# The last column range taken block by block, an epilogue in parts of 3, 3, 1 and 1 blocks, and tile 0's table on GpSimd, in an 8-core graph attention layer

## The chip, the cores and the metric

The kernel runs on the 8 cores of one Trainium2 chip. Each core computes 1024 of the 8192 output rows, with no traffic between cores. The metric is the device time of the slowest core in microseconds (us). A core has TensorE (matmuls; PE in the profile, PEld its weight loads), VectorE (DVE), ScalarE (ACT), GpSimd (POOL) and SyncE (SP, which only issues DMAs here), each with its own instruction stream in program order; semaphores order them against each other.

## The reference

A graph attention layer with a dense 0/1 adjacency matrix (8192 x 8192, int32) and node features `x` (8192 x 128, f32), cut to what matters:

```python
Wh = h @ W_w.T
e = leaky_relu((Wh @ a1)[:, None] + (Wh @ a2)[None, :], 0.2)
alpha = softmax(where(adj == 0, -1e9, e), axis=1)
agg = alpha @ Wh
y = h + where(agg > 0, agg, expm1(agg))
out = (y - mean(y)) * rsqrt(var(y) + 1e-5) * gamma + beta   # per row
```

## The kernel before

A core owns 1024 rows, in 8 blocks of 128. The 8192 columns (neighbours) come in 64 tiles of 128. For tile t the kernel loads a 128 x 1024 piece of the transposed adjacency (columns on partitions, own rows along the free axis). VectorE makes the weights of a tile in one instruction (L625): the smaller of the adjacency word and the larger of a row factor `p` (PSUM, `p_one` or `p_two` by stage) and a column factor `g_cols`. TensorE multiplies, for each block b, the 128 x 128 weights of the tile by the tile's table (L307, `product(t, b)`) and adds to that block's sums in `acc`. The table is `x` scaled by the column factor `q_cols`, plus a 129th column with `q_cols` itself, which collects the denominator. ScalarE scales the tables (L476); those of the first 8 tiles go to `own_scaled`. The projection by W comes after the sum over neighbours, so it is done once per block, in the epilogue.

The 64 tiles fall in four stages (`STAGES`), at whose borders the running maximum can rise and ScalarE rescales `acc` (`rescale`, L470) part by part. Loads are issued by SP in one fixed order (`loads_of`); a tile's load waits until VectorE is done with the buffer 20 tiles back. The last 12 tiles (52 to 63, `ENDS`) are loaded in two column ranges (`SPANS`): first blocks 0 to 4 of all 12 tiles, then blocks 5 to 7 of all 12. VectorE makes their weights in that order, one instruction each (128 x 640, then 128 x 384), and counts them in `end_ready`.

The order of TensorE's work in the last 12 tiles is written by hand (L399 to L423). Within a range it takes the first tiles tile by tile (`end_tile`), and the last few block by block (`end_block`, `BY_BLOCK` = 3 tiles in the first range, 6 in the second), so that blocks finish one after another. The epilogue works on `PARTS` of 3, 2, 2 and 1 blocks, and each part owns one of the four banks of `acc`. For part k: ScalarE copies the sums out of PSUM (`take_sums`, L483); TensorE transposes them (`turn`, L362); ScalarE copies those back (`take_turned`, L490); TensorE multiplies by W (`project`, L374); ScalarE takes the exponential and the positive part, both scaled by the inverse denominator `rden` (L498, L504); VectorE makes `rden` (`invert`, L651 and L654), adds the pieces up (L660, L669), takes mean and variance (L677 to L688), then centres and scales (L694, L704); GpSimd makes the inverse deviation (L785); SP stores the part (L268). Parts 0 and 1 are turned and projected in `p_two`, part 2 in `p_one`, part 3 in `p_two`.

At the start, ScalarE makes for stage 0 in this order: the first half of `p`, the factors `g_cols` and `q_cols`, the denominators' column (`join_own`, L448), tile 0's table (`scale_tile(0)`), then the second half of `p` (`p_half(0, 1)`).

## Time and profile before

| | |
|---|---|
| median of 3 runs | 146.64 us (146.56 to 147.07) |
| the profiled execution | 148.37 us, its slowest core's span 145.7 us |
| spans of its 8 cores | 143.2 to 145.7 us; core 2 is the slowest |
| busy on core 2 | PE 129.9 us (89%), DVE 117.1 (80%), ACT 43.0 (30%), POOL 4.0 (3%) |
| moved by DMA on core 2 | 38.62 MB |

A row of a timeline gives the start, the length, the engine, the source line, what was written from what, how many records were merged, and in brackets how long the engine had been idle before and whose signal ended that. One `product` leaves two PE records, and so does one projection of a block; the transposition of a block leaves one. Neighbouring rows of an engine may overlap, since a row lasts until its results are out. Everything below is from core 2 unless another core is named.

### The profile page before, as it was taken

What the parts mean: (1) busy time and instruction counts of PE and PEld (TensorE: products, weight loads), DVE (VectorE), ACT (ScalarE), POOL (GpSimd) and SP (SyncE); (2) the same over time, 40 slices, a digit from 0 to 9 for tenths busy, and PEclk for the clock granted to TensorE, in tenths of its full rate; (3) what the DMA queues carried; (4) which work ended last, traced back from release to release, by engine and by line L of the source; (5) the groups of instructions that cost most, each with busy time, mean ns of one, the idle gap of its engine ahead of it and who ended that gap; (6) DMA issues with size and microseconds to landing.
All of it is one profiled execution on the core that took longest, in us unless ns stands there. A gap on an engine that the chain in (4) does not pass through costs nothing.

```text
span 145.7 us, 2935 instructions; the slowest of 8 cores (143.2 to 145.7 us)
## 1 busy us (share of the span) xinstructions
PE 129.9 (89%) x1091; PEld 123.3 (85%) x1091; DVE 117.1 (80%) x304; ACT 43.0 (30%) x142; POOL 4.0 (3%) x12
## 2 busy tenths in 40 slices
PE   4758999999999899999999999999999999949910
PEld 2435899999999799989899899999999999949800
DVE  0398999999699699978798997887867977768583
ACT  3117800046900026940000057960000000263340
POOL 3000000000000000000000000000000000002221
PEclk9999999999999999999999999999999999999995
DMA  6699999999999999999999999999999994000301
GB/s 97 127 300 303 358 322 319 331 342 313 334 324 322 316 318 338 335 337 303 331 349 328 345 278 321 350 322 339 332 314 300 343 310 144 16 0 2 88 0 54
DMA packets 14637, 38.62 MB, mean 265 GB/s; under 512 B 1568, under 2 KB 4384, under 8 KB 14624
## 3 DMA queue, kind: packets, MB, share of 16 engines
q1 hardware_dynamic: 14624, 38.45, 82.4%
q8 instruction: 8, 0.13, 0.3%
q14 instruction: 5, 0.04, 0.1%
HBM read 37.91 MB, written 0.52 MB: 264 GB/s over the span
## 4 chain that ended last, share of the span: by engine, by line
DMA 59%; SPq 20%; DVE 8%; PE 6%; issue 3%; ACT 2%; DVEq 0%; ACTq 0%
DMA adj_sb<-adj_flat 59%; SPq L251 9%; SPq L258 6%; DVE wgt L625 5%; SPq L238 5%; PE acc L307 5%; ACT work L498 1%; ACT agg L504 1%; DVE stats L677 1%; DVE agg L669 1%; DVE work L694 0%; PE p_one L374 0%; PE p_two L374 0%; PE p_two L362 0%; SPq L261 0%
## 5 line engine op out<-in xcount | busy, mean ns | idle before, releaser
L307 PE MATMUL acc<-x_sb,wgt 128*128 128x129 f32 x896 | 103.3, 276 | 1.5 <-DVE wgt L625 1.5
L307 PEld LDWEIGHTS acc<-x_sb,wgt 128*128 128x128 f32 x896 | 101.2, 192 | 3.1 <-DVE wgt L625 2.5
L625 DVE SCALAR_TENSOR_TENSOR wgt<-p_one,g_cols,adj_sb 128x1024 f32<-128x1024 f32 (+2 forms) x48 | 47.3, 1015 | 10.6 <-DMA adj_sb<-adj_flat 10.1
L625 DVE SCALAR_TENSOR_TENSOR wgt<-p_two,g_cols,adj_sb 128x1024 f32<-128x1024 f32 (+1 forms) x29 | 35.9, 1245 | 4.7 <-DMA adj_sb<-adj_flat 3.9
L476 ACT ACTIVATE x_sb<-x_sb,q_cols 128x128 f32<-128x128 f32 x56 | 17.2, 421 | 0.1
L307 PE MATMUL acc<-own_scaled,wgt 128*128 128x129 f32 x128 | 15.4, 278 | 0.8 <-DVE wgt L625 0.8
L307 PEld LDWEIGHTS acc<-own_scaled,wgt 128*128 128x128 f32 x128 | 14.7, 192 | 1.7 <-ACT own_scaled L476 0.9
L573 DVE CUSTOM_DVE_ANT_0 junk<-x_sb,work 128x128 f32<-128x128 f32 x64 | 14.6, 286 | 0.1
L442 ACT ACTIVATE g_cols<-gap 128x12 f32<-128x12 f32 (+2 forms) x4 | 0.8, 212 | 42.1 <-DVE gap L594 42.1
L483 ACT COPY sums<-acc 128x258 f32<-128x258 f32 (+2 forms) x4 | 1.5, 384 | 30.0 <-PE acc L307 30.0
L295 PE MATMUL acc<-zeros 128*128 128x387 bf16 x21 | 5.9, 421 | 1.9 <-POOL zeros L793 1.9
L470 ACT ACTIVATE acc<-acc,shrink 128x129 f32<-128x129 f32 x24 | 6.5, 358 | 3.0 <-PE acc L307 3.0
L785 POOL TENSOR_TENSOR rstd<-var_eps,minus_half 128x2 f32<-128x2 f32 (+2 forms) x4 | 2.9, 727 | 137.7 <-DVE var_eps L688 137.7
L560 DVE CUSTOM_DVE_ANT_0 junk<-x_sb,p_two 128x128 f32<-128x128 f32 x4 | 0.9, 285 | 6.2 <-DMA x_sb<-x_flat 6.2
L295 PEld LDWEIGHTS acc<-zeros 128*128 128x128 bf16 x21 | 2.5, 124 | 3.5 <-POOL zeros L793 1.9
L573 DVE DVE_READ_ACCUMULATOR2_ANT s_cols<- 128x1 f32 x64 | 5.3, 82 | 0.0
L435 ACT ACTIVATE p_two<-agg 128x512 f32<-128x512 f32 x4 | 2.4, 596 | 5.5 <-DVE agg L608 5.5
L435 ACT ACTIVATE p_one<-agg 128x512 f32<-128x512 f32 x4 | 2.4, 602 | 4.5 <-DVE agg L608 4.5
L608 DVE TENSOR_SCALAR agg<-si_sb,top 128x512 f32<-128x512 f32 x7 | 3.4, 479 | 0.0
L660 DVE SCALAR_TENSOR_TENSOR work<-work,x_sb 128x256 f32<-128x256 f32 (+2 forms) x4 | 1.7, 423 | 2.0 <-ACT work L498 2.0
L362 PE MATMUL p_two<-ident,sums 128*128 128x128 f32 x6 | 1.3, 300 | 2.1 <-ACT sums L483 2.1
L498 ACT ACTIVATE work<-p_two,rden 128x128 f32<-128x128 f32 x6 | 1.9, 365 | 4.3 <-DVE rden L654 2.3
(60 smaller groups left out, 46.7 us busy)
## 6 DMA issues: line engine op xcount, KB each, us to landing
adj_sb<-adj_flat SPq DMA_DIRECT2D x52, 512.0 KB, 17.7
x_sb<-x_flat SPq DMA_DIRECT2D x16, 258.0 KB, 16.4
adj_sb<-adj_flat SPq DMA_DIRECT2D x12, 320.0 KB, 16.0
adj_sb<-adj_flat SPq DMA_DIRECT2D x12, 192.0 KB, 11.5
out<-work SPq DMA_DIRECT2D x2, 128.0 KB, 1.8
out<-work SPq DMA_DIRECT2D x1, 192.0 KB, 2.1
aw_sb<-a_and_w SPq DMA_DIRECT2D x1, 65.0 KB, 2.1
wgb_sb<-w_t_and_rows SPq DMA_DIRECT2D x1, 65.0 KB, 7.0
```

Of the source, the lines that this page charges most:

```text
L238: sp.dma_start(x_sb[:, first:first + count, :].rearrange("p b k -> p (b k)"), rows).then_inc(x_loaded[n], 16)
L251: sp.dma_start(adj_sb[:, t % BUFS, :], piece(f"a{t}")).then_inc(adj_loaded[t % BUFS], 16)
L258: sp.dma_start(adj_sb[:, t % BUFS, span(c)], piece(f"{'bc'[c]}{t}")).then_inc(end_sem(t, c), 16)
L295: nc.tensor.matmul(acc[:, n % BANKS, 0:3 * DB], zeros[:, 0:P], zeros[:, :], start=True, stop=True, skip_group_check=True)
L307: return nc.tensor.matmul(acc_of(b), wgt[:, t % SLOTS, b * P:(b + 1) * P], table_of(t), start=False, stop=t == NT - 1, skip_group_check=True)
L435: nc.scalar.activation((p_two, p_one)[s % 2][:, halves(h)], rise[:, halves(h)], ACT.Exp, scale=SLOPE - 1.0).then_inc(p_ready, 1)
L470: nc.scalar.activation(acc_of(b), acc_of(b), ACT.Copy, scale=shrink[:, s, b:b + 1]).then_inc(rescaled, 1)
L476: nc.scalar.activation(table_of(t)[:, 0:D], x_sb[:, t, 0:D], ACT.Copy, scale=q_cols[:, t:t + 1]).then_inc(scaled, 1)
L498: nc.scalar.activation(work[:, b, :], blocks_of(k, proj_ps[k])[:, b - b0, :], ACT.Exp, scale=rden[:, b:b + 1]).then_inc(exp_ready, 1)
L573: ins = nc.vector.tensor_tensor_reduce(junk[:, n % 2, k, :], x_sb[:, t, 0:D], v2_row, 1.0, 0.0, ALU.mult, ALU.add, s_cols[:, t:t + 1])
L608: nc.vector.tensor_scalar(rise[:, halves(h)], si, top_of(s), 0.0, ALU.add, ALU.max).then_inc(rise_ready, 1)
L625: return nc.vector.scalar_tensor_tensor(out=wgt[:, t % SLOTS, part], in0=(p_two, p_one)[s % 2][:, part], scalar=g_cols[:, t:t + 1], in1=ad ...
```

## The change

Five things move.

1. `BY_BLOCK` is 4, and for the first range only: tiles 52 to 59 go tile by tile, tiles 60 to 63 block by block. The second range (blocks 5 to 7) goes wholly by block: all 12 tiles of block 5, then of block 6, then of block 7 (`late_block`). Only block 5 waits, product by product, for its weights.
2. `PARTS` become blocks 0-2, 3-5, 6 and 7, with the banks of `acc`, the steps of `rescale` and the stores along with them.
3. Part 1 is turned in `acc`'s bank 0 and projected in bank 1, whose sums have been copied out by then. The waits of `turn(1)` and `project(1)` on part 0's readers of `p_two` go away.
4. ScalarE's and VectorE's epilogue follow the new parts; VectorE inverts part 2 after `add_positive(1)` and part 3 after `add_positive(2)`.
5. Tile 0's table is made by GpSimd (`first_scaled`), not by ScalarE.

```diff
-BY_BLOCK = (3, 6)
+BY_BLOCK = 4
-PARTS = [(0, 3), (3, 5), (5, 7), (7, 8)]
+PARTS = [(0, 3), (3, 6), (6, 7), (7, 8)]
...
-        turn_ps = [(p_two, p_two, p_one, p_two)[k][:, 0:512] for k in range(len(PARTS))]
-        proj_ps = [(p_two, p_two, p_one, p_two)[k][:, 512:1024] for k in range(len(PARTS))]
+        turn_ps = [p_two[:, 0:512], acc[:, 0, :], p_one[:, 0:512], p_two[:, 0:512]]
+        proj_ps = [p_two[:, 512:1024], acc[:, 1, :], p_one[:, 512:1024], p_two[:, 512:1024]]
...
             def tile(t):
                 if t > 0:
                     pe.wait_ge(e_ready, t + 1)
-                pe.wait_ge(scaled, t + 1)
+                    pe.wait_ge(scaled, t)
+                else:
+                    pe.wait_ge(first_scaled, 1)
+                    pe.wait_ge(q_joined, 1)
...
+            def late_block(b, n0, n1):
+                for n in range(n0, n1):
+                    if b == SPANS[1][0]:
+
+                        pe.wait_ge(end_ready, ENDS + n + 1)
+                    mm = product(NT - ENDS + n, b)
+                if n1 == ENDS:
+                    mm.then_inc(block_done, 1)
...
             turn(0)
             end_block(4)
-            for t in range(NT - ENDS, NT - BY_BLOCK[1]):
-                end_tile(t, 1)
...
+            late_block(5, 0, 2)
+            project(0)
+            late_block(5, 2, ENDS)
+            late_block(6, 0, 3)
+            turn(1)
...
             p_half(0, 0)
             factors(0)
             join_own()
-            scale_tile(0)
             p_half(0, 1)
...
+            pool.wait_ge(x_loaded[0], 16)
+            pool.wait_ge(q_ready, 1)
+            nc.gpsimd.tensor_scalar(own_scaled[:, 0, 0:D], x_sb[:, 0, 0:D], q_cols[:, 0:1], None,
+                                    ALU.mult).then_inc(first_scaled, 1)
```

TensorE from behind the transposition of part 0 to the last transposition, before (L307 products, L362 `turn`, L374 `project`):

```order
L307 MATMUL acc<-x_sb,wgt 128x129 x6
L374 MATMUL p_two<-wgb_sb,num_t 128x128 x3
L307 MATMUL acc<-x_sb,wgt 128x129 x3
L362 MATMUL p_two<-ident,sums 128x128 x2
L307 MATMUL acc<-x_sb,wgt 128x129 x6
L374 MATMUL p_two<-wgb_sb,num_t 128x128 x2
L307 MATMUL acc<-x_sb,wgt 128x129 x21
L362 MATMUL p_one<-ident,sums 128x128 x2
L307 MATMUL acc<-x_sb,wgt 128x129 x3
L374 MATMUL p_one<-wgb_sb,num_t 128x128 x2
```

and the same stretch of TensorE now (L308 products, L373 `turn`, L385 `project`):

```order
L308 MATMUL acc<-x_sb,wgt 128x129 x6
L385 MATMUL p_two<-wgb_sb,num_t 128x128 x3
L308 MATMUL acc<-x_sb,wgt 128x129 x13
L373 MATMUL acc<-ident,sums 128x128 x3
L308 MATMUL acc<-x_sb,wgt 128x129 x4
L385 MATMUL acc<-wgb_sb,num_t 128x128 x3
L308 MATMUL acc<-x_sb,wgt 128x129 x9
L373 MATMUL p_one<-ident,sums 128x128
L308 MATMUL acc<-x_sb,wgt 128x129 x3
L385 MATMUL p_one<-wgb_sb,num_t 128x128
L308 MATMUL acc<-x_sb,wgt 128x129 x5
L373 MATMUL p_two<-ident,sums 128x128
```

The second `turn` moved from 3 products behind the first `project` to 13 behind it, and behind the last products of block 7 stands now one block's `turn` and `project` alone.

VectorE's last instructions before, from the centring of part 1 on (den and rden are `invert`, agg and work the sums, BN the mean and variance):

```order
L694 SCALAR_TENSOR_TENSOR work<-agg,mean_var,wide_sb 128x128 x2
L704 SCALAR_TENSOR_TENSOR work<-work,rstd,wide_sb 128x128 x2
L651 TENSOR_SCALAR den<-sums 128x2
L654 RECIPROCAL rden<-den 128x2
L651 TENSOR_SCALAR den<-sums 128x1
L654 RECIPROCAL rden<-den 128x1
L660 SCALAR_TENSOR_TENSOR work<-work,x_sb 128x256
L669 SCALAR_TENSOR_TENSOR agg<-agg,work 128x256
```

and VectorE now, from the centring of part 1 to the statistics of part 2:

```order
L691 SCALAR_TENSOR_TENSOR work<-agg,mean_var,wide_sb 128x128 x3
L701 SCALAR_TENSOR_TENSOR work<-work,rstd,wide_sb 128x128 x3
L657 SCALAR_TENSOR_TENSOR work<-work,x_sb 128x128
L666 SCALAR_TENSOR_TENSOR agg<-agg,work 128x128
L648 TENSOR_SCALAR den<-sums 128x1
L651 RECIPROCAL rden<-den 128x1
L674 BN_STATS stats<-agg 128x6
```

Part 3's inverse (the lower den and rden of one block) moved from ahead of part 2's additions to behind them.

## Rows read from the trace of the kernel before

**Rows 1.** Spans of the cores, the slowest one.

```profile
core 2: 145.7 us, clock 0.989
```

**Rows 2.** The page's 40 equal slices: busy tenths of the DMA engines.

```profile
DMA  6699999999999999999999999999999994000301
```

**Rows 3.** Timeline, PE: start, length, line, work, records, idle before.

```profile
80.82 43.59 PE L307 MATMUL acc<-x_sb,wgt 128*128 128x129 f32 x386 [0.34 <-DVE wgt L625]
...
124.31 0.55 PE L362 MATMUL p_two<-ident,sums 128*128 128x128 f32 x3
124.69 1.50 PE L307 MATMUL acc<-x_sb,wgt 128*128 128x129 f32 x12
...
129.63 0.44 PE L362 MATMUL p_two<-ident,sums 128*128 128x128 f32 x2 [2.09 <-ACT sums L483]
...
131.24 0.61 PE L374 MATMUL p_two<-wgb_sb,num_t 128*128 128x128 f32 x4
131.69 4.86 PE L307 MATMUL acc<-x_sb,wgt 128*128 128x129 f32 x42
...
136.62 0.83 PE L307 MATMUL acc<-x_sb,wgt 128*128 128x129 f32 x6
```

**Rows 4.** Timeline, ACT, in the epilogue.

```profile
123.78 0.48 ACT L483 COPY sums<-acc 128x387 f32<-128x387 f32 x1 [26.78 <-PE acc L307]
...
127.65 0.88 ACT L498 ACTIVATE work<-p_two,rden 128x128 f32<-128x128 f32 x3 [2.27 <-DVE rden L654]
...
129.16 0.41 ACT L483 COPY sums<-acc 128x258 f32<-128x258 f32 x1
...
139.00 0.28 ACT L490 COPY num_t<-p_two 128x128 f32<-128x128 f32 x1
139.87 0.37 ACT L498 ACTIVATE work<-p_two,rden 128x128 f32<-128x128 f32 x1 [0.58 <-PE p_two L374]
```

**Rows 5.** Timeline, DVE, from the last weights on.

```profile
124.55 2.72 DVE L625 SCALAR_TENSOR_TENSOR wgt<-p_one,g_cols,adj_sb 128x384 f32<-128x384 f32 x5 [1.25 <-DMA adj_sb<-adj_flat]
...
127.38 0.18 DVE L654 RECIPROCAL rden<-den 128x3 f32<-128x3 f32 x1
...
129.93 0.68 DVE L677 BATCH_NORM_STATS2 stats<-agg 128x6 f32<-128x128 f32 x3
...
140.46 0.28 DVE L660 SCALAR_TENSOR_TENSOR work<-work,x_sb 128x128 f32<-128x128 f32 x1
...
141.72 0.15 DVE L688 TENSOR_SCALAR var_eps<-mean_var 128x1 f32<-128x1 f32 x1
...
142.57 0.87 DVE L704 SCALAR_TENSOR_TENSOR work<-work,rstd,wide_sb 128x128 f32<-128x128 f32 x3
```

**Rows 6.** Timeline, POOL: one at the start, the first and last deviation.

```profile
1.18 0.29 POOL L790 TENSOR_SCALAR_AFFINE_SELECT ident<-ident 128x128 f32<-128x128 f32 x1 [0.24 <-POOL ident L788]
...
131.12 0.88 POOL L785 TENSOR_TENSOR rstd<-var_eps,minus_half 128x3 f32<-128x3 f32 x1 [129.23 <-DVE var_eps L688]
...
141.95 0.59 POOL L785 TENSOR_TENSOR rstd<-var_eps,minus_half 128x1 f32<-128x1 f32 x1 [0.62 <-DVE var_eps L688]
```

**Rows 7.** Timeline of core 3, PE, the same `turn(1)`.

```profile
128.26 0.44 PE L362 MATMUL p_two<-ident,sums 128*128 128x128 f32 x2 [1.34 <-ACT sums L483]
```

**Rows 8.** Timeline of the start, all engines, tile 0 and tile 1.

```profile
12.84 0.40 ACT L476 ACTIVATE own_scaled<-x_sb,q_cols 128x128 f32<-128x128 f32 x1
13.15 0.58 ACT L435 ACTIVATE p_two<-agg 128x512 f32<-128x512 f32 x1
...
13.41 2.33 PE L307 MATMUL acc<-own_scaled,wgt 128*128 128x129 f32 x16 [0.51 <-DVE wgt L625]
...
13.77 2.18 DVE L625 SCALAR_TENSOR_TENSOR wgt<-p_two,g_cols,adj_sb 128x512 f32<-128x512 f32 x2 [0.51 <-ACT p_two L435]
...
16.00 11.24 PE L307 MATMUL acc<-own_scaled,wgt 128*128 128x129 f32 x96 [0.27 <-DVE wgt L625]
```

**Rows 9.** Waits of core 2: who for whom, us in total, times, longest.

```profile
PE acc L307 <- DVE wgt L625: 2.3, 6, 0.5
```

More of the change, by code:

```diff
@@ L175, in gat_kernel @@
         rescaled = sem("rescaled")
+        first_scaled = sem("first_scaled")
         scaled = sem("scaled")
@@ L339, in tile, with end_block, end_tile @@
                 mm.then_inc(used, 1)
-            def end_block(b, n0=0, n1=None):
-                count = BY_BLOCK[0 if b < SPANS[0][1] else 1]
-                for n in range(n0, count if n1 is None else n1):
-                    mm = product(NT - count + n, b)
-                if n1 is None:
+            def end_block(b):
+                for t in range(NT - BY_BLOCK, NT):
+                    mm = product(t, b)
+                mm.then_inc(block_done, 1)
[5 more added lines that the diff above has]
+                if n1 == ENDS:
                     mm.then_inc(block_done, 1)
-            def end_tile(t, c):
-                pe.wait_ge(end_ready, c * ENDS + t - (NT - ENDS) + 1)
-                for b in range(*SPANS[c]):
+            def end_tile(t):
+                pe.wait_ge(end_ready, t - (NT - ENDS) + 1)
+                for b in range(*SPANS[0]):
                     product(t, b)
@@ L357, in turn @@
                 pe.wait_ge(sums_taken, k + 1)
-                if k in (1, 3):
-                    pe.wait_ge(num_t_ready, (k + 1) // 2)
+                if k == 3:
+                    pe.wait_ge(num_t_ready, 1)
                 for b in range(b0, b1):
@@ L369, in project @@
                 pe.wait_ge(tail_loaded, 16)
-                if k in (1, 3):
-                    pe.wait_ge(pos_ready, PARTS[k // 2][1])
+                if k == 3:
+                    pe.wait_ge(pos_ready, PARTS[0][1])
                 for b in range(b0, b1):
@@ L397, in _ @@
                 tile(t)
-            pe.wait_ge(scaled, NT)
-            for t in range(NT - ENDS, NT - BY_BLOCK[0]):
-                end_tile(t, 0)
+            pe.wait_ge(scaled, NT - 1)
+            for t in range(NT - ENDS, NT - BY_BLOCK):
+                end_tile(t)
             pe.wait_ge(end_ready, ENDS)
@@ L406, in _ @@
             end_block(4)
-            for t in range(NT - ENDS, NT - BY_BLOCK[1]):
-                end_tile(t, 1)
-                if t == NT - ENDS:
-                    project(0)
-                if t == NT - ENDS + 1:
-                    turn(1)
-                if t == NT - ENDS + 3:
-                    project(1)
-            pe.wait_ge(end_ready, 2 * ENDS)
-            end_block(5)
-            end_block(6)
-            end_block(7, 0, 3)
+            late_block(5, 0, 2)
[3 more added lines that the diff above has]
+            turn(1)
+            late_block(6, 3, 7)
+            project(1)
+            late_block(6, 7, ENDS)
+            late_block(7, 0, 4)
             turn(2)
-            end_block(7, 3)
+            late_block(7, 4, 7)
             project(2)
+            late_block(7, 7, ENDS)
             turn(3)
@@ L534, in _ @@
                     scale_tile(t)
-            take_sums(0)
-            take_turned(0)
-            exponential(0)
-            positive(0)
-            take_sums(1)
-            take_turned(1)
-            exponential(1)
-            positive(1)
-            take_sums(2)
-            take_turned(2)
-            take_sums(3)
-            exponential(2)
-            positive(2)
-            take_turned(3)
-            exponential(3)
-            positive(3)
+            for k in range(len(PARTS)):
+                take_sums(k)
+                take_turned(k)
+                exponential(k)
+                positive(k)
         @block.vector
@@ L748, in _ @@
                     end_tile(t, c)
-            dve.wait_ge(rows_ready, 1)
             def total(k):
@@ L756, in total @@
                 variance(k)
+            dve.wait_ge(rows_ready, 1)
             invert(0)
@@ L761, in _ @@
             centre(0)
+            scale(0)
             add_exponential(1)
-            scale(0)
             add_positive(1)
+            invert(2)
             statistics(1)
@@ L769, in _ @@
             scale(1)
-            invert(2)
+            add_exponential(2)
+            add_positive(2)
             invert(3)
-            total(2)
+            statistics(2)
+            moments(2)
+            variance(2)
+            centre(2)
             total(3)
-            centre(2)
             centre(3)
```

## The prediction

> **What bounds the kernel now.** I read the spans first: core 2 ends at 145.7 us [rows 1], and the execution took 148.37, so 2.67 us lie outside the span. Then the slices: the DMA engines are full until slice 33 of 40, some 120 us, and nearly idle behind it [rows 2]. The timeline of PE says which engine carries the end: from 80.82 one row of products runs 43.59 us without a wait [rows 3], so in the last stage TensorE is behind VectorE and the loads, and what is left at 124 us is TensorE's backlog plus the epilogue. The earlier waits of TensorE for weights, 2.3 us in 6 waits [rows 9], come while the loads set the pace; whatever TensorE gains ahead of them it waits out there.
>
> From the first transposition on, the reader is to see three losses. **First**, `turn(1)` begins at 129.63 after 2.09 us of idle TensorE [rows 3]. It waits for the sums of part 1, which ScalarE copies at 129.16, directly behind the six activations of part 0 that began at 127.65 [rows 4]; these waited for `rden`, which VectorE made at 127.38, behind its last weights [rows 5]. On core 3 the same idle time is 1.34 us [rows 7]: there `rden` came early, and the activations waited for `project(0)`. The eight cores lie between these two, four of them at 1.34 or 1.35. **Second**, behind the last product (136.62 + 0.83 = 137.45, rows 3) part 3's chain stands in a queue: ScalarE copies its transposed sums at 139.00 only [rows 4], because the activations of part 2, two blocks, come before. **Third**, VectorE's last additions, statistics and scalings are of three blocks, the two of part 2 and part 3's [rows 5].
>
> **The price list**, all from the rows. A product is 43.59 / 193 = 0.225 us (386 records, two each). A transposition is (124.69 - 124.31) / 3 = 0.13 a block, a projection (131.69 - 131.24) / 2 = 0.22 a block [rows 3]. Products of one block after another into the same sums cost no more: the 42 records from 131.69, mostly six in a row into one block, take 4.86 us, 0.116 each, against 0.113 in the long row. A copy of three blocks is 0.48, of one 0.28, a signal to TensorE 0.05 [rows 4]. Six activations hold ScalarE from 127.65 to 129.16, 1.51 us, and are out 0.14 later.
>
> **TensorE in the tail, core 2.** `turn(0)` has 56 products ahead of it where there were 57, so it comes 0.23 earlier, at 124.08. The sums that it needs are complete after 52 products, not 54, so the copy (0.48) still hides behind block 3's four products (0.90). From there to the end of block 7 stand 40 products (9.00), 7 transposed blocks (0.91) and 7 projected ones (1.54): 11.45 us, so 135.53, and 0.16 for the last result to be out (0.83 less three products): 135.69 with no wait. Now the waits. TensorE reaches `turn(1)` behind `turn(0)`, 4 + 12 + 3 products and `project(0)`: 124.08 + 0.39 + 4.28 + 0.66 = 129.41. The activations of part 0 still begin at 127.65, since `rden` moves nowhere, so the copy of part 1 begins at 129.16 as before, takes 0.48 and lets `turn(1)` go at 129.69: **0.28 us of wait in place of 2.09**. Block 7 ends at 135.97 against 137.45, 1.5 us earlier. The later handovers fit: `project(1)` has four products (0.90) to cover the copy back (0.48), `turn(2)` has nine and waits at most for ScalarE's six activations (1.51), which four plus five products (2.03) cover; `project(2)` has three (0.68) over a copy of 0.28, with 0.1 to spare. I price these at 0 to 0.2 together and take 0.
>
> **What is late next.** Behind block 7, ScalarE's and TensorE's chain for one block is copy 0.27, `turn` 0.4, copy 0.28, `project` 0.6: it would have part 3 ready for its exponential at 137.6. VectorE is later. Part 1 has three blocks now: its projection is in at 129.69 + 0.39 + 0.90 + 0.87 = 131.85 (three blocks, 0.66, and 0.2 for results and signal, as 0.61 for two), its six activations are out 1.65 later, 133.50; the addition (0.6) ends at 134.1, `invert(2)` takes 0.3, statistics to variance of three blocks 1.1 (129.93 to where GpSimd begins, 131.12, less the signal; rows 5, 6): 135.4. GpSimd's deviation of three takes 0.97 with its signal [rows 6], the scaling 0.87 [rows 5]: 137.2. Then the two additions of part 2 (0.68, as from 140.46), and `invert(3)` (0.38): part 3's inverse is there at 138.2, and its exponential begins at 138.3, **0.7 us later than ScalarE could**. While it runs, VectorE does part 2's statistics and centring, until 139.1. From there the end is as before: 140.46 to 141.87 for addition to variance (1.41), so 140.5; GpSimd 0.67; then one scaling (0.35) in place of three (0.87), since centring and `scale(2)` go beside GpSimd: 141.6. From the last scaling to the end of the span it was 145.7 - 143.44 = 2.26: 143.8. **Core 2 gains 1.9 us**, up to 2.1 if the last store no longer queues behind part 2's, whose scaling ended 0.26 ahead of it.
>
> **The other kind of core** (core 3) has 0.75 us less idle to lose [rows 7], and in return its activations of part 0 come with `project(0)`, so the new wait at `turn(1)` is about 0.05, not 0.28. Its gain is about 0.5 smaller, 1.4 to 1.6. Which kind is slowest in the undisturbed runs the trace does not say; I take 1.8, between the ends 1.4 and 2.1.
>
> **The start.** ScalarE loses 0.31 us of `scale_tile(0)` (from 12.84 to the next activation, 13.15), so the second half of `p`, VectorE's weights at 13.77 and tile 1 come about 0.3 earlier [rows 8]. Cover: TensorE then waits 0.3 more at one of the waits paced by the loads [rows 9]. I take 0 and bound it by 0.3. GpSimd's multiplication stands in no row; the nearest are 0.29 us for a 128 x 128 select and 0.88 for powers of three columns [rows 6]. I take the first, being the same tile. Its inputs are there before ScalarE's 12.84; TensorE waits for VectorE's first half until 13.41 anyway, and tile 0 (8 products, 1.8 us) must begin by 14.1 for tile 1 at 16.00 [rows 8]. So 1.2 us are hidden, either value costs nothing, and nothing else is queued on GpSimd until its first deviation. **Rescaling**: block 3 now waits for block 5's rescaling as well. From block 2's last product, ScalarE needs six steps (1.65) and 0.1 to 0.25 for results and signals, and TensorE is at block 3 again after 8 products (1.80): 0 to 0.1 us at each of three borders, the last alone uncovered. It stays inside the ends above.
>
> **The rivals.** *The loads catch TensorE*: block by block, block 5 needs all 12 weights of the range by 128.3, where `end_block(5)` came after 134. VectorE's last weights end at 127.27 [rows 5], 1.0 us to spare on the slowest core; likewise tiles 60 to 63 of the first range are wanted 1.3 us earlier. Where loads are 0.5 to 1.5 us later than here, the gain shrinks to 0.3 to 1.3: 145.3 to 146.3. *`turn(1)` keeps its wait*: if part 1's copy comes as late behind part 0's activations as the 2.09 us say, only the shorter end is left, about 0.7 us: 145.9. Against it, block 5 and three products of block 6 now lie there. *The start passes through*: where TensorE never waits for the loads, 0.3 more: 144.4. *GpSimd's table is late* (slower): every us beyond the 1.2 hidden delays tile 1; the later load waits give back up to 1.5 (2.3 less the two at the start, rows 8 and 9) and the tail 1.8. It decides from an instruction of 4.5 us, and is slower by over 0.5% from 5.2: 147.4 and up. Against it: the first deviation was GpSimd's first of that kind and, at 0.88 for three columns against 0.59 for one, shows no such surcharge; the first select took 0.29.
>
> The Trainium skill (GPSIMD Engine Reference, Instruction dispatch) says that the first call of a freshly loaded GpSimd kernel also pays a load of its code of about 6 us that no row shows; by that rule the time would be an estimated 148.1, in the last rival. The first select and the first power [rows 6] do not bear it out here.
>
> **How the numbers follow.** The profiled execution, 148.37, lies 1.73 above the median; its core 2 would come to 146.3 there. On the median, 146.64 - 1.8 = 144.8. Chances: the forecast (144.4 to 145.3) 0.64, the start passing through 0.08, late loads 0.14, a kept wait 0.08, GpSimd late 0.06. The range 144.1 to 146.0 takes in the first two with their bounds, half of the third and most of the fourth. A measurement of this kernel tells about 0.5% (0.73 us) from no change. Faster by that is under 145.91: 0.64 + 0.08 + 0.07 + 0.02 = 0.81; slower 0.06; the same 0.13.
>
> **What would show it.** Right: idle time before `turn(1)` under 0.4 us; products of block 7 ending 1.0 to 1.5 us earlier; part 3's exponential waiting for `rden`, not for `project(3)`; GpSimd's multiplication under 1 us and second-half weights 0.3 earlier. Wrong: waits for weights inside block 5, a GpSimd row of several us, or a TensorE wait for `rescaled`.

## The result, and the profile after

The changed kernel takes **144.89 us** in the median of 5 runs (144.36 to 145.0) against 146.82 (146.56 to 147.07) for the kernel before in the same rounds: a ratio of 0.9852, 95% interval 0.9817 to 0.9886. The profiled execution took 144.89; its slowest core is core 4.

```profile
core 4: 142.9 us, clock 0.985
```

So 1.99 us lie outside the span. The page's slices and chain for this core:

```profile
DMA  4999999999999999999999999999999997100111
...
DMA 39%; PE 36%; SPq 14%; DVE 5%; issue 2%; ACT 1%; POOL 1%; POOLq 0%; DVEq 0%
```

The loads are done as before [rows 2]. The chain goes by the loads and VectorE's weights up to 80.48 us and by TensorE from there to 131.46. Before, TensorE had 6% of it on core 2, whose last weights came late, and 38% on core 3. What the change touches is the stretch behind the loads. TensorE there, in the timeline of core 4 (start, length, line, work, records, idle before):

```profile
124.00 0.49 PE L373 MATMUL p_two<-ident,sums 128*128 128x128 f32 x3
...
126.34 3.07 PE L308 MATMUL acc<-x_sb,wgt 128*128 128x129 f32 x26
129.31 0.55 PE L373 MATMUL acc<-ident,sums 128*128 128x128 f32 x3
...
134.38 1.28 PE L308 MATMUL acc<-x_sb,wgt 128*128 128x129 f32 x10
136.02 0.33 PE L373 MATMUL p_two<-ident,sums 128*128 128x128 f32 x1 [0.36 <-ACT sums L492]
136.70 0.49 PE L385 MATMUL p_two<-wgb_sb,num_t 128*128 128x128 f32 x2 [0.35 <-ACT num_t L499]
```

`turn(1)` at 129.31 carries no bracket: the 2.09 us of [rows 3] and the 1.34 of [rows 7] are gone, on all eight cores. It does not begin earlier for that: it stands 129.31 - 124.00 = 5.31 us behind the first transposition on every core, where it stood at 4.57 to 5.32 before. What is won is that products now run in the time in which TensorE had waited for it. From the first transposition to the end of the last product it is 135.66 - 124.00 = 11.66 us (11.67 or 11.68 on the other cores); before, 137.45 - 124.31 = 13.14 on core 2 [rows 3] and 12.39 on core 3, whose last row of products was

```profile
135.25 0.83 PE L307 MATMUL acc<-x_sb,wgt 128*128 128x129 f32 x6
```

behind a first transposition at 123.69. ScalarE on core 4 after the change:

```profile
126.54 0.88 ACT L507 ACTIVATE work<-p_two,rden 128x128 f32<-128x128 f32 x3 [1.53 <-PE p_two L385]
...
128.77 0.48 ACT L492 COPY sums<-acc 128x387 f32<-128x387 f32 x1 [0.58 <-PE acc L308]
...
131.46 0.88 ACT L507 ACTIVATE work<-acc,rden 128x128 f32<-128x128 f32 x3 [1.09 <-PE acc L385]
...
137.80 0.37 ACT L507 ACTIVATE work<-p_two,rden 128x128 f32<-128x128 f32 x1 [1.15 <-DVE rden L651]
```

The activations of part 0 wait for `project(0)`, not for `rden` as in [rows 4]. The copy of part 1 at 128.77 waits for block 5's products, not for ScalarE's activations as at 129.16 in [rows 4], and ends 0.06 ahead of `turn(1)`, which it releases. The last row is part 3's exponential: it waits for VectorE's inverse, although its projection was in at 136.70 + 0.49 = 137.19. VectorE, the last microseconds:

```profile
136.76 0.28 DVE L657 SCALAR_TENSOR_TENSOR work<-work,x_sb 128x128 f32<-128x128 f32 x1
...
137.54 0.16 DVE L651 RECIPROCAL rden<-den 128x1 f32<-128x1 f32 x1
...
138.48 0.28 DVE L657 SCALAR_TENSOR_TENSOR work<-work,x_sb 128x128 f32<-128x128 f32 x1
...
139.74 0.15 DVE L685 TENSOR_SCALAR var_eps<-mean_var 128x1 f32<-128x1 f32 x1
...
140.60 0.35 DVE L701 SCALAR_TENSOR_TENSOR work<-work,rstd,wide_sb 128x128 f32<-128x128 f32 x1 [0.18 <-POOL rstd L786]
```

The last row is one block's scaling, where [rows 5] had three; its end, 140.95, is 1.95 us ahead of the span's end, before 2.26 (spans are printed to 0.1 us, so such differences are good to 0.05). At the start:

```profile
11.62 3.01 DVE L622 SCALAR_TENSOR_TENSOR wgt<-p_two,g_cols,adj_sb 128x512 f32<-128x512 f32 x3
...
11.86 0.61 POOL L798 TENSOR_SCALAR own_scaled<-x_sb,q_cols 128x128 f32<-128x128 f32 x1 [9.99 <-ACT q_cols L453]
...
12.52 7.71 PE L308 MATMUL acc<-own_scaled,wgt 128*128 128x129 f32 x61 [0.53 <-ACT x_sb L465]
...
14.68 1.86 PEld L308 LDWEIGHTS acc<-own_scaled,wgt 128*128 128x128 f32 x16 [0.30 <-DVE wgt L622]
```

GpSimd's multiplication took 0.61 us (the same within 0.01 on the other cores) and ended as tile 0's first product began. VectorE goes through its weights without the 0.51 of idle time of [rows 8]. Tile 1's weights load 14.68 - 11.62 = 3.06 us behind the first half-weights' start; before it was 16.00 [rows 8] - 12.51 = 3.49 (12.51 is where VectorE began its first half).

Since the first transposition comes at another time in each execution and on each core (after: 122.42 to 124.00), I compare from it to the end of the core's span, called the **tail** below:

| core | 0 | 1 | 2 | 3 | 4 | 5 | 6 | 7 |
|---|---|---|---|---|---|---|---|---|
| before, us | 21.26 | 20.71 | 21.39 | 20.71 | 21.15 | 20.66 | 21.03 | 20.70 |
| after, us | 18.98 | 19.03 | 18.95 | 19.09 | 18.90 | 18.92 | 18.99 | 18.98 |

The tail is 1.6 to 2.4 us shorter, and within 0.2 us the same on all cores; the means are 20.94 and 18.99. The first transposition itself comes 0.22 earlier in the mean of the eight (123.19 to 122.97). What earns the tail's 2 us, and what the start is worth, the profile alone does not tell: the change does five things at once.

### The profile page after: what moved, and what is told of

Its sections match the earlier page's. It is cut to its first block, busy times and chain, and to the rows that moved or that the text cites. A ratio compares the mean times of both kernels' runs of the same rounds, so it can differ in the third digit from the quotient of the medians.

```text
span 142.9 us, 2935 instructions; the slowest of 8 cores (141.4 to 142.9 us)
## 1 busy us (share of the span) xinstructions
PE 130.8 (91%) x1091; PEld 123.6 (86%) x1091; DVE 117.2 (82%) x304; ACT 42.7 (30%) x141; POOL 4.7 (3%) x13
## 4 chain that ended last, share of the span: by engine, by line
DMA 39%; PE 36%; SPq 14%; DVE 5%; issue 2%; ACT 1%; POOL 1%; POOLq 0%; DVEq 0%
DMA adj_sb<-adj_flat 39%; PE acc L308 34%; SPq L252 8%; SPq L239 5%; DVE wgt L622 2%; POOL rstd L786 1%; DVE work L701 1%; ACT work L507 1%; DVE agg L666 1%; ACT agg L513 1%; DVE stats L674 1%; PE acc L385 0%; PE p_two L385 0%; POOLq L86 0%; PE acc L373 0%
## 5 line engine op out<-in xcount | busy, mean ns | idle before, releaser
L308 PE MATMUL acc<-x_sb,wgt 128*128 128x129 f32 x896 | 104.8, 277 | 1.4 <-DVE wgt L622 1.2
L308 PEld LDWEIGHTS acc<-x_sb,wgt 128*128 128x128 f32 x896 | 101.8, 192 | 3.9 <-DVE wgt L622 3.5
L308 PEld LDWEIGHTS acc<-own_scaled,wgt 128*128 128x128 f32 x128 | 14.6, 192 | 1.4 <-POOL own_scaled L798 0.9
L308 PE MATMUL acc<-own_scaled,wgt 128*128 128x129 f32 x128 | 15.2, 278 | 0.6 <-ACT x_sb L465 0.5
L492 ACT COPY sums<-acc 128x387 f32<-128x387 f32 (+1 forms) x4 | 1.5, 382 | 27.5 <-PE acc L308 27.5
L786 POOL TENSOR_TENSOR rstd<-var_eps,minus_half 128x3 f32<-128x3 f32 (+1 forms) x4 | 3.0, 738 | 125.1 <-DVE var_eps L685 125.1
L657 DVE SCALAR_TENSOR_TENSOR work<-work,x_sb 128x384 f32<-128x384 f32 (+1 forms) x4 | 1.7, 421 | 2.8 <-ACT work L507 2.8
L701 DVE SCALAR_TENSOR_TENSOR work<-work,rstd,wide_sb 128x128 f32<-128x128 f32 x8 | 2.4, 347 | 0.4 <-POOL rstd L786 0.4
L691 DVE SCALAR_TENSOR_TENSOR work<-agg,mean_var,wide_sb 128x128 f32<-128x128 f32 x8 | 2.4, 342 | 0.0
```

The source lines that it names most:

```text
L308: return nc.tensor.matmul(acc_of(b), wgt[:, t % SLOTS, b * P:(b + 1) * P], table_of(t), start=False, stop=t == NT - 1, skip_group_check=True)
L701: nc.vector.scalar_tensor_tensor(out=work[:, b, :], in0=work[:, b, :], scalar=rstd[:, b:b + 1], in1=beta_sb[:, :], op0=ALU.mult, op1=ALU.a ...
L786: nc.gpsimd.tensor_tensor(rstd[:, b0:b1], var_eps[:, b0:b1], minus_half[:, b0:b1], ALU.pow).then_inc(rstd_ready, 1)
```

## The experiments

My theory: the order by block earns it all, by filling `turn(1)`'s wait; the new parts make VectorE late; the freed banks and the start give nothing. The rivals: the parts earn part of it (one block last in place of two), the banks do, or the start passes through. Every edit is against the changed kernel; ratios are to the kernel before in the same rounds. The kernels below whose tail is the change's own, and the change itself, lie between 0.982 and 0.9852, so the ratio cannot tell differences of 0.3%; for these I go by the tails.

**The table back on ScalarE.**

```diff
             join_own()
+            act.wait_ge(q_joined, 1)
+            nc.scalar.activation(own_scaled[:, 0, 0:D], x_sb[:, 0, 0:D], ACT.Copy,
+                                 scale=q_cols[:, 0:1]).then_inc(first_scaled, 1)
             p_half(0, 1)
...
-            nc.gpsimd.tensor_scalar(own_scaled[:, 0, 0:D], x_sb[:, 0, 0:D], q_cols[:, 0:1], None,
-                                    ALU.mult).then_inc(first_scaled, 1)
```

> The changed kernel with tile 0's table made by ScalarE again, between the denominators' column and the second half of p; all else as changed. Theory (the 0.3 us won at the start are waited out where the loads set the pace): the second half of tile 0's weights comes 0.3 us later again, and the time is that of the changed kernel, 144.9 us, within 0.2; the end, from the first transposition of the sums to the end of the span, stays 18.9 us. Rival (the start's gain passes through to the end): 145.2 or more, and the first transposition of the sums comes 0.3 us later on all cores.

0.9839 (0.9808 to 0.987), tails 18.91 to 19.03, first transposition at 122.68 in the mean: not slower than the change. The 0.43 us won at the start are waited out later.

**`turn(1)` right behind block 5**, three products earlier:

```diff
-            late_block(6, 0, 3)
             turn(1)
-            late_block(6, 3, 7)
+            late_block(6, 0, 4)
             project(1)
-            late_block(6, 7, ENDS)
+            late_block(6, 4, ENDS)
```

> The changed kernel with the transposition of part 1 directly behind block 5, ahead of three products of block 6, and its projection again four products behind it. TensorE must then idle 0.6 us for the copy of part 1's sums, and its last product ends 0.6 us later. Theory (behind the sums of part 1 VectorE's program sets the end, and TensorE has 0.7 us to spare behind block 7): the end from the first transposition stays 18.9 us, time 144.9. Rival (TensorE's last product sets the end): 19.5 us and 145.5.

0.9848 (0.9817 to 0.9879), tails 18.92 to 19.12. TensorE does wait (timeline of core 2):

```profile
128.56 0.55 PE L373 MATMUL acc<-ident,sums 128*128 128x128 f32 x3 [0.57 <-ACT sums L491]
```

`turn(1)` begins 128.56 - 123.25 = 5.31 us behind the first transposition, as in the change: the copy of the sums sets it, not its place among the products. So part 1 reaches VectorE no sooner, and 0.57 us of idle TensorE cost nothing: behind it TensorE is ahead of VectorE.

**`turn(1)` four products later** than in the change (the split at 7 and 11):

```diff
-            late_block(6, 0, 3)
+            late_block(6, 0, 7)
             turn(1)
-            late_block(6, 3, 7)
+            late_block(6, 7, 11)
             project(1)
-            late_block(6, 7, ENDS)
+            late_block(6, 11, ENDS)
```

> The changed kernel with the transposition of part 1 four products of block 6 later, so that TensorE never idles ahead of it; its projection again four products behind it. TensorE does the same work with no wait added up to the last product, but part 1's exponential begins 0.9 us later. Theory (the way through part 1's sums, activations and VectorE's program sets the end): the end from the first transposition is 0.8 to 0.9 us longer, 19.8, time 145.7. Rival (TensorE's last product sets the end): 18.9 to 19.1 us and 144.9 to 145.1.

0.9917 (0.9886 to 0.9948), tails 19.68 to 19.76: 0.75 us longer for four products (0.90). No idle time stands before `turn(1)`, which comes 6.14 us behind the first transposition in place of 5.31; part 1 simply reaches ScalarE and VectorE later, and nothing makes it good. With the run before: the end hangs on when part 1 gets to VectorE, not on TensorE's idle time.

**VectorE's list reordered**: part 3's inverse ahead of part 1's scaling, and the steps of parts 2 and 3 in turns (`total(3)` is part 3's additions, statistics and variance in one).

```diff
+            invert(3)
             scale(1)
             add_exponential(2)
             add_positive(2)
-            invert(3)
             statistics(2)
+            add_exponential(3)
             moments(2)
+            add_positive(3)
             variance(2)
+            statistics(3)
             centre(2)
-            total(3)
+            moments(3)
+            variance(3)
```

> The changed kernel with another order of VectorE's last steps: part 3's inverse ahead of part 1's scaling, and the statistics of part 2 and the additions and statistics of part 3 in turns. No step is added or left out. Theory (VectorE's program sets the end, and part 3's exponential waits 0.6 us for its inverse): the exponential of part 3 begins when its projection is in, and the end from the first transposition is 0.4 to 0.5 us shorter, 18.4 to 18.5; time 144.4 to 144.5. Rival (TensorE's last product sets the end, the late inverse is hidden): 18.9 us, 144.9.

0.9823 (0.979 to 0.9856); tails 18.54 to 18.68, 0.4 shorter. VectorE's list sets the end.

**Only the inverse of part 3 ahead of `scale(1)`**, the rest of the list as in the change:

```diff
+            invert(3)
             scale(1)
             add_exponential(2)
             add_positive(2)
-            invert(3)
```

> The changed kernel with one step of VectorE moved: part 3's inverse stands ahead of part 1's scaling instead of behind part 2's additions; the rest of VectorE's order is kept. Theory (VectorE's list of steps is full to the end, so a step that is moved ahead only makes room for nothing): part 3's exponential begins 0.6 us earlier, when its projection is in, but the end from the first transposition stays 18.95 to 19.1 us, ratio to the kernel before 0.985. Rival (the late inverse itself costs the 0.6 to 0.7 us that the prediction named): 18.3 to 18.4 us, ratio 0.981.

0.9836 (0.98 to 0.9872), tails 19.07 to 19.17: 0.1 longer, not shorter. The wait is gone, as ScalarE shows on core 2:

```profile
136.54 0.37 ACT L507 ACTIVATE work<-p_two,rden 128x128 f32<-128x128 f32 x1 [0.58 <-PE p_two L385]
```

but VectorE takes part 3's exponential up (L657, the second row) only behind part 2's steps:

```profile
136.37 0.28 DVE L657 SCALAR_TENSOR_TENSOR work<-work,x_sb 128x128 f32<-128x128 f32 x1
...
137.71 0.34 DVE L691 SCALAR_TENSOR_TENSOR work<-agg,mean_var,wide_sb 128x128 f32<-128x128 f32 x1
137.97 0.28 DVE L657 SCALAR_TENSOR_TENSOR work<-work,x_sb 128x128 f32<-128x128 f32 x1
```

So the late inverse, which the profile names as ScalarE's wait, costs nothing by itself: VectorE's full list behind part 1 is the limit.

**Part 1 in `p_two`'s bank again**, with the waits for its readers:

```diff
-        turn_ps = [p_two[:, 0:512], acc[:, 0, :], p_one[:, 0:512], p_two[:, 0:512]]
+        turn_ps = [p_two[:, 0:512], p_two[:, 0:512], p_one[:, 0:512], p_two[:, 0:512]]
...
-                if k == 3:
+                if k in (1, 3):
 
-                    pe.wait_ge(num_t_ready, 1)
+                    pe.wait_ge(num_t_ready, (k + 1) // 2)
```

(and `project` alike).

> The changed kernel with part 1 turned and projected in p_two again, so with the waits for part 0's transposed sums and part 0's positive parts ahead of them. In the changed kernel part 0's positive parts are out 2.4 us before part 1's projection starts. Theory (the freed accumulator banks are worth nothing in this order, since both waits are long met): the end from the first transposition stays 18.95 us, time as the changed kernel, ratio to the kernel before 0.985. Rival (the banks take away a wait): the projection of part 1 waits, and the end is at least 0.3 us longer.

0.9836 (0.9767 to 0.9906), tails 18.90 to 19.07: the freed banks give nothing; `p_two`'s readers are long done.

**The old parts in the new order.**

```diff
-PARTS = [(0, 3), (3, 6), (6, 7), (7, 8)]
+PARTS = [(0, 3), (3, 5), (5, 7), (7, 8)]
```

> The changed kernel with the parts of the kernel before (blocks 0-2, 3-4, 5-6, 7); block by block order, banks, VectorE's order and the table on GpSimd as changed. Theory A (the parts of one block at the end are what shortens VectorE's last steps): the end from the first transposition is 0.5 us or more longer than 18.95, ratio 0.989 or more. Theory B (what counts is the time at which the part ahead of the last is through VectorE, and with two blocks instead of three part 1 is through 1.0 us earlier, with two instead of one part 2 takes 0.5 longer): 18.3 to 18.95 us, ratio 0.981 to 0.985.

0.9808 (0.9741 to 0.9876), tails 18.32 to 18.58: 0.6 **shorter** than with the new parts, in the mean. ScalarE and VectorE on core 5:

```profile
136.58 0.37 ACT L507 ACTIVATE work<-p_two,rden 128x128 f32<-128x128 f32 x1 [0.58 <-PE p_two L385]
```

```profile
131.25 0.42 DVE L657 SCALAR_TENSOR_TENSOR work<-work,x_sb 128x256 f32<-128x256 f32 x1
...
135.73 0.16 DVE L651 RECIPROCAL rden<-den 128x1 f32<-128x1 f32 x1
...
137.13 0.28 DVE L657 SCALAR_TENSOR_TENSOR work<-work,x_sb 128x128 f32<-128x128 f32 x1
...
138.73 0.88 DVE L701 SCALAR_TENSOR_TENSOR work<-work,rstd,wide_sb 128x128 f32<-128x128 f32 x3
```

The inverse is there at 135.89, ahead of the projection, and part 3's addition follows its exponential at once (137.13, 0.55 behind its start; in the change 0.68). Part 1 of two blocks starts VectorE's queue earlier (131.25 - 123.52 = 7.73 us behind the first transposition; in the change 132.37 - 124.00 = 8.37) and is shorter there, and that is worth more than a last scaling of one block (0.35) in place of three (0.88).

**The new parts in the old order**: the last column range tile by tile for its first six tiles.

```diff
-            late_block(5, 0, 2)
-            project(0)
-            late_block(5, 2, ENDS)
-            late_block(6, 0, 3)
+            for n in range(6):
+                pe.wait_ge(end_ready, ENDS + n + 1)
+                for b in range(*SPANS[1]):
+                    product(NT - ENDS + n, b)
+                if n == 0:
+                    project(0)
+            late_block(5, 6, ENDS)
+            late_block(6, 6, 9)
             turn(1)
...
```

> The changed kernel, parts and all, but with the last column range begun tile by tile: blocks 5 to 7 of tiles 52 to 57, then the last six tiles block by block, as the kernel before did. Block 5 is complete after 24 products of the range instead of 12, so part 1's transposition comes about 2.7 us later. Theory (the order by block is what the new parts need, part 1's way through VectorE sets the end): the end from the first transposition is 21.4 to 21.8 us, longer than the 20.7 to 21.4 of the kernel before; ratio 1.000 to 1.008. Rival (the parts alone give the gain): 19 to 19.5 us, ratio 0.985 to 0.99.

1.0045 (1.0023 to 1.0068), tails 21.60 to 21.68. TensorE on core 0:

```profile
123.80 0.49 PE L373 MATMUL p_two<-ident,sums 128*128 128x128 f32 x3
...
131.79 0.55 PE L373 MATMUL acc<-ident,sums 128*128 128x128 f32 x3
...
135.81 0.33 PE L373 MATMUL p_one<-ident,sums 128*128 128x128 f32 x1 [1.46 <-ACT sums L496]
```

`turn(1)` comes 7.99 us behind `turn(0)` in place of 5.31, and the wait moves to `turn(2)`, for a sum that ScalarE copies behind part 1's activations. This wait comes from the places that the edit gives the later steps, but it does not set the end: part 3's exponential waits 1.80 us for VectorE's inverse, and the tail is longer by 2.65, as much as `turn(1)` is later (2.68). With these two runs, the change and the kernel before, the order and the parts stand in all four pairings (mean tails in us; the kernel before also has its own banks, VectorE list and start):

| | old parts | new parts |
|---|---|---|
| old order | 20.94 (before) | 21.64 |
| order by block | 18.39 | 18.99 (the change) |

The order by block is worth 2.6 to 2.7 us of tail with either parts, the whole gain and more; the new parts cost 0.6 to 0.7 with either order.

**GpSimd made slower** by 2 and by 8 multiplications whose results nobody reads (n = 2, n = 8):

```diff
+            for n in range(8):
+                nc.gpsimd.tensor_scalar(num_t[:, n, :], x_sb[:, 0, 0:D], q_cols[:, 0:1], None, ALU.mult)
             nc.gpsimd.tensor_scalar(own_scaled[:, 0, 0:D], x_sb[:, 0, 0:D], q_cols[:, 0:1], None,
```

> The changed kernel with two more multiplications on GpSimd ahead of tile 0's table, 1.2 us in all. TensorE begins tile 0 about 1.2 us later and tile 1 about 0.9 us later. Theory (what TensorE loses at the start it has back from the waits for weights while the loads set the pace; eight such multiplications lost 4.7 us at the start and 2.7 to 3 at the end): the first transposition of the sums comes at the time of the changed kernel, 122.6 to 123.0 us in the mean of the cores, the end behind it stays 18.95, ratio 0.985. Rival (TensorE's start goes through to the end): 0.9 us later, ratio 0.991.

With 2: 0.982 (0.9778 to 0.9861), not slower than the change, though TensorE began at 13.99 on core 0 (after, core 0: 12.26):

```profile
13.99 12.78 PE L308 MATMUL acc<-own_scaled,wgt 128*128 128x129 f32 x112 [1.69 <-POOL own_scaled L800]
```

In the mean of the cores the first product came 1.24 later than in the change and the first transposition, at 122.42, 0.55 earlier: the loss is waited out, within the scatter of the cores (on core 0 alone the first transposition was 1.09 later). Tails were 18.89 to 19.02, and 19.52 on core 4, where `turn(1)` waited 0.43.

> The changed kernel with eight more multiplications of the same size on GpSimd ahead of tile 0's table, into memory that is not used yet: each 0.5 to 0.6 us, so the table is 4 to 5 us late. Theory (a late table delays tile 1 by what exceeds 0.3 us, and the waits for weights where the loads set the pace give back 0.5 to 1.5 us): the first transposition of the sums comes 2.5 to 4 us later, the end behind it stays 18.95 us, ratio to the kernel before 1.002 to 1.013. Rival (TensorE catches up wholly, the loads set the pace to the end): ratio 0.985 to 0.99.

With 8: 1.0061 (1.0021 to 1.0101), tails 18.92 to 19.06, first transposition at 125.69 in the mean. TensorE on core 0:

```profile
17.04 15.41 PE L308 MATMUL acc<-own_scaled,wgt 128*128 128x129 f32 x112 [5.31 <-POOL own_scaled L800]
```

The same 112 records in the changed kernel, on core 0:

```profile
12.26 13.41 PE L308 MATMUL acc<-own_scaled,wgt 128*128 128x129 f32 x112 [0.52 <-ACT x_sb L465]
```

They start 4.78 us later than that and take 2.00 longer: 6.8 us late at the 112th record on core 0, 5.9 in the mean of the cores. With 2 more multiplications the same records took 12.78, since the waits for weights that the change has there were gone. Here they take 2.63 us more than that, since the granted clock had fallen (below; 1.9 us in the mean). At the first transposition 3.9 us are left on core 0 and 2.7 in the mean (125.69 against 122.97). So the stretch between them gave back 2.9 us on core 0 and 3.2 in the mean, where the change lists 1.0 us of waits for weights on core 0, and the kernel before 2.3 on core 2 [rows 9]. With 8 more the stretch took 94.14 to 94.17 us on every core, TensorE at work throughout; that room is used up. Where it was, the windows of the products tell (core 0, L308 alone: stretch, length, PE busy and records, PEld, clock, DMA share, GB/s), in the changed kernel:

```profile
40.00:50.00 10.00, 9.27 (x81) 8.90 (x80) 1.00 1.01 319
...
70.00:80.00 10.00, 9.69 (x84) 9.28 (x82) 1.00 1.00 335
...
100.00:110.00 10.00, 10.00 (x92) 10.00 (x91) 1.00 1.00 321
```

and with 8 more multiplications:

```profile
40.00:50.00 10.00, 10.00 (x90) 9.86 (x89) 1.00 0.97 296
...
70.00:80.00 10.00, 10.00 (x92) 10.00 (x91) 1.00 1.01 343
...
100.00:110.00 10.00, 10.00 (x92) 10.00 (x91) 1.00 1.00 325
```

A window counts the records at its borders too. In the six windows from 30 to 90 the change runs 521 records and the kernel with 8 more 545: 24 fewer, some 24 x 0.113 = 2.7 us of room, close to the 2.9 given back. Much of it lies in gaps that no wait row lists.

**A better list for VectorE.** The reordered list again, now with part 3's inverse behind part 2's first addition and the statistics of both parts ahead of `centre(2)`:

```diff
-            scale(1)
             add_exponential(2)
-            add_positive(2)
             invert(3)
+            scale(1)
+            add_positive(2)
             statistics(2)
+            add_exponential(3)
             moments(2)
+            add_positive(3)
             variance(2)
+            statistics(3)
+            moments(3)
+            variance(3)
             centre(2)
-            total(3)
-            centre(3)
             scale(2)
+            centre(3)
             scale(3)
```

> The changed kernel with VectorE's last steps in an order that keeps part 3's own steps apart by one step of part 2: part 2's first addition, part 3's inverse, part 1's scaling, then the two parts in turns, and part 2's centring and scaling under GpSimd's last step. No step is added or left out. Theory (VectorE's order sets the end until TensorE's and ScalarE's chain for part 3 does): the end from the first transposition is 18.1 to 18.3 us, 0.7 shorter than the changed kernel's 18.95, ratio to the kernel before 0.979 to 0.981. Rival (another order gives no more than the 18.6 us of the first one tried): 18.5 to 18.7.

0.9812 (0.9776 to 0.9849), tails 18.46 to 18.52, longer than the 18.1 to 18.3 of my theory. VectorE on core 4, the end:

```profile
138.50 0.34 DVE L691 SCALAR_TENSOR_TENSOR work<-agg,mean_var,wide_sb 128x128 f32<-128x128 f32 x1
138.96 0.35 DVE L701 SCALAR_TENSOR_TENSOR work<-work,rstd,wide_sb 128x128 f32<-128x128 f32 x1
139.23 0.35 DVE L691 SCALAR_TENSOR_TENSOR work<-agg,mean_var,wide_sb 128x128 f32<-128x128 f32 x1
139.68 0.35 DVE L701 SCALAR_TENSOR_TENSOR work<-work,rstd,wide_sb 128x128 f32<-128x128 f32 x1
```

Part 3's centring (139.23) stands behind part 2's scaling (138.96), which can begin only when part 2's own centring, the row above it, is out at 138.84. The scaling does not wait for GpSimd, as the next expectation has it: part 2's deviation was there at 138.54. Part 3's deviation was there at 139.26, so part 3's scaling (139.68) waits for its centring. So the last pair swapped, with part 3's centring in the gap:

```diff
             centre(2)
-            scale(2)
             centre(3)
+            scale(2)
             scale(3)
```

> The order before this one, with part 3's centring ahead of part 2's scaling. In that run part 3's centring began only at 139.23, behind part 2's scaling, which had waited for GpSimd, and part 3's scaling waited for the centring, not for GpSimd. Theory (VectorE's order still sets the end there): part 3's scaling begins when GpSimd is done, 0.3 to 0.4 us earlier, and the end from the first transposition is 18.05 to 18.2 us; ratio to the kernel before 0.977 to 0.981. Rival (TensorE's and ScalarE's chain of part 3 is the bound by now): 18.4 to 18.5.

**143.54 us, 0.9775 (0.974 to 0.9809)**: faster than the kernel before, and by its interval, which does not touch the change's own from other rounds, and by its tails faster than the change. VectorE on core 4:

```profile
138.11 0.60 DVE L691 SCALAR_TENSOR_TENSOR work<-agg,mean_var,wide_sb 128x128 f32<-128x128 f32 x2
138.63 0.62 DVE L701 SCALAR_TENSOR_TENSOR work<-work,rstd,wide_sb 128x128 f32<-128x128 f32 x2
```

Tails are 18.27 to 18.33 on six cores, 0.1 above what I expected: the two last scalings now end 0.27 apart, and from the last one to the end of the span it is 2.18 to 2.21 in place of 1.99 in the run before (the last section has more on this). They are 18.72 and 18.80 on two cores, where `turn(1)` waits. On core 0:

```profile
128.08 0.55 PE L373 MATMUL acc<-ident,sums 128*128 128x128 f32 x3 [0.30 <-ACT sums L492]
```

ScalarE shows why: the activations of part 0 wait for a late `rden` there.

```profile
126.00 0.88 ACT L507 ACTIVATE work<-p_two,rden 128x128 f32<-128x128 f32 x3 [2.62 <-DVE rden L651]
```

As on core 4 of the run with 2, `turn(1)` comes 0.4 to 0.5 later by it, and the tail is as much longer. The old parts together with a reordered list were not tried.

## Why the prediction held, and where it did not

**The time** (144.8, measured 144.89) and the sign came as forecast, by the mechanism named first: `turn(1)`'s idle time filled by products that had stood behind it. The two kernels that undo one half each show it: the old order loses 2.7 us, the old parts lose nothing. That the figure came within 0.1 us is partly luck: the sum was too small for either kind of core (below), and the kernel before was at 146.82 in these rounds, not 146.64.

**`turn(0)` 0.23 earlier**: 0.22 in the mean, inside the scatter of the cores, so consistent rather than shown.

**`turn(1)`'s wait**: 0.28 and 0.05 were expected for two kinds of core. The rows list none, but the single records show a trace of one: from the start of the last product record to that of `turn(1)` it is 0.17 or 0.18 us on all eight cores, against 0.11 in the run with `turn(1)` four products later, so 0.06 of wait, about what was worked out for core 3's kind. The step that failed is **the split into two kinds of core**. I carried core 2's late `rden` [rows 5] into the new kernel as if it belonged to the core. It changes from execution to execution: `rden` was out 0.5 to 3.2 us behind the first transposition on the cores of the profile before, and 1.1 to 2.5 on those after, early enough that the activations of part 0 waited for `project(0)` on all of them and the tails fell together within 0.2. In the runs with this order it came as late as 3.5 to 3.7 on three cores, and there `turn(1)` waited 0.30 to 0.43.

**Block 7's products 1.0 to 1.5 us earlier**: from the first transposition 1.5 on core 2's kind and 0.7 on core 3's (12.39 to 11.67), with 0.2 more for the first transposition.

**The sum of the tail** was too long. For core 2 it was 143.8 - 124.08 = 19.72, measured 18.95. The 0.77 are the wait that did not come (0.28), the way from the last scaling to the end of the span (1.95 in place of 2.26, 0.31: the last store is issued at once and no longer 0.18 us late behind part 2's, which I named and took as nothing) and 0.2 of small steps. For the other kind it was 20.71 + 0.23 - 1.4 to 1.6 = 19.3 to 19.5, measured 19.09 on core 3. Behind the last product, then, the change wins about 0.95 us on every core (8.25 to 8.39 before, 7.28 to 7.37 after), where the sum had 143.8 - 135.97 = 7.83, so 0.4. The gain in the tail is 2.4 on core 2's kind and 1.6 on the other; with the 0.2 ahead of it 2.6 against the 1.9 to 2.1 of the sum, and 1.8 against 1.4 to 1.6. The 1.8 was taken from between the two sums, and the median's 1.93 lies between the two gains; that the two errors of the sums leave it so close is luck.

**VectorE late**: part 3's exponential waits for `rden`, 0.57 beyond its projection's usual 0.58 (0.7 was worked out). But reading it as a loss of its own was wrong: taking that wait away gained nothing. And I did not ask whether the regrouping earns anything at all: it costs 0.6, which the order by block pays for. The third of the losses that I named, three blocks in VectorE's last scalings, is gone, but what that saves is more than lost ahead of it, in part 1's third block.

**The start**: 0.43 won (0.31 expected; the step that left ScalarE had also waited: 0.23 lay between its start and the start ahead of it, 12.61 to 12.84, where the next step now follows in 0.10), taken as nothing, and nothing it is. The multiplication's price, 0.61, lay between the bounds 0.29 and 0.88 and not at the lower end that I took; it costs nothing either way. The rescaling shows no wait.

**The rivals.** Loads that catch TensorE: only as the 0.30 to 0.43 above; no wait for weights stands inside block 5. `turn(1)` keeping its wait: it did not. The start passing through: refuted by two runs. GpSimd late: its rule for the point from which the kernel is slower, an instruction of 5.2 us and 147.4, was met by the run with 8 more (4.80 + 0.60 us, 147.74, ratio 1.0061), but not by its terms: in the mean the load-paced stretch gave back 3.2 us in place of at most 1.5, and a clock that fell took 1.9 that I had not counted. The two errors nearly cancel. The rule of the Trainium skill (GPSIMD Engine Reference, Instruction dispatch), about 6 us for the first call of a freshly loaded kernel, would have put the first product at an estimated 18.5. The trace does not bear it out for this instruction: the product came at 12.52, 0.05 behind the end of GpSimd's row.

**Open**: why the first transposition comes at 122 to 124 from one execution and core to another, and the last weights up to 3.4 us behind it; and which kind of core is slowest in the runs that left no trace.

## What to carry to other kernels

An engine's idle time in the tail is worth filling when what it delays feeds the engine that ends last, and worth nothing otherwise: the same 0.57 us of idle TensorE cost nothing, while four products ahead of a handover, with no idle time at all, cost 0.75. A wait that the profile names (here for an inverse) is a loss only if the next consumer is free: read the whole list of the last engine, and try its order before its sizes. How much lateness a load-paced stretch swallows is read from how many records it runs per window against a run that fills the same windows, not from its wait rows (here 2.7 us against 1.0 listed; 2.9 were swallowed).

## What the runs showed of the hardware

The granted clock: after 5.31 us of idle TensorE it was at the lower of its two levels, 1.2 GHz, when the products began (windows of core 0 with 8 more multiplications: stretch, length, PE busy and records, clock, DMA share, GB/s):

```profile
17.00:20.00 3.00, 2.96 (x13) 0.50 1.01 333
20.00:22.00 2.00, 2.00 (x11) 0.50 0.95 315
22.00:24.00 2.00, 2.00 (x17) 0.86 1.04 345
```

In the first two stretches 24 records take 4.96 us, 0.21 each, against 0.113 at the full 2.4 GHz. On all eight cores the first stretch stands at 0.50 to 0.52. After 1.69 us of idle time, in the run with 2, it stayed at 1.00. GpSimd's 128 x 128 multiplications take 0.60 each back to back (8 in 4.80) and 0.61 alone, twice the 0.29 of its select [rows 6].

The way from the end of the last scaling to the end of the span hangs on the store ahead of the last. Where the two last scalings ended 0.53 us or more apart (the change, and the runs with the new parts but the last one), the last store was issued 0.03 us behind its scaling, the issue took 0.34, and the span ended 1.98 to 2.08 us behind the scaling. Where they ended 0.26 to 0.28 apart (the kernel before, the old parts in the new order, and the last run), the issue came 0.14 to 0.18 behind, took 0.43 to 0.47, and the span ended 2.18 to 2.40 behind the scaling.
